# A gated graph network on one core: the first slot gets a program of its own

### What does this kernel compute?

```python
def reference(x, adj, w3_w, w3_b, u3_w, u3_b, w4_w, w4_b, w5_w, w5_b, u5_w, u5_b):   # x: 32 x 256 x 256, adj: 256 x 256
    h = jnp.maximum(_layernorm(x, axis=-1), 0.0)
    for _ in range(3):
        a = jnp.einsum('nm,bmd->bnd', adj, h)
        av = jnp.concatenate([a, a], axis=-1)          # in_mat and out_mat are both adj
        z = sigmoid(_lin(av, w3_w, w3_b) + _lin(h, u3_w, u3_b))
        r = sigmoid(_lin(av, w4_w, w4_b) + _lin(h, u3_w, u3_b))
        hv = tanh(_lin(av, w5_w, w5_b) + _lin(r * h, u5_w, u5_b))
        h = (1.0 - z) * h + z * hv
    return x + h
```

### What was edited?

Slot 0 is taken out of the common slot function and written out on each engine. In it: the x of group 0 is loaded in three pieces on two queues, and statistics and scale go by graph; ScalarE's ReLU writes the high part straight from x; GpSimd writes the centred, scaled rows ahead of their ReLU, and the readers (VectorE, ScalarE) apply the ReLU; GpSimd also folds w3 and w5 and adds the biases; group 1's state is turned by TensorE and takes no trip through DRAM; TensorE turns the later weights between products, and runs 12 idle turns of the identity twice. In slot 1, VectorE splits the aggregate ahead of its block transposes. The loop over the other slots keeps its operations; its semaphore counts move. Core of the diff:

```diff
-            load_x(0, 0)
-            load_mat("u3")
-            load_mat("w3")
+            sp.dma_start(x_in[0][:, 0], x_groups[0][:, 0, 0]).then_inc(first_x_loaded[0], 16)
+            sp.dma_start(x_in[0][:, NC:RC], x_groups[0][:, 1]).then_inc(first_x_loaded[1], 16)
+            load_mat("w4")
+            load_x(1, 1)
+            load_mat("w5")
...
+            def centre(n, s, part):                                   # GpSimd
+                pool.wait_ge(first_scale_done, n)
+                for rc in part:
+                    ins = nc.gpsimd.tensor_scalar(h0_rows[s][:, rc], x_in[s][:, rc], inv_std[s][:, rc:rc + 1],
+                                                  shift[s][:, rc:rc + 1], ALU.mult, ALU.add)
+                ins.then_inc(centred_done if n == 1 else h0_done, 1)
+            for b in range(GB):
+                half = range(NC * b, NC * (b + 1))
+                first_inv_std(b + 1, 0, half)
+                centre(b + 1, 0, half)
+            fold("w3")
+            fold("w5")
+            sum_biases()
+            first_inv_std(GB + 1, 1, range(RC))
+            centre(GB + 1, 1, range(RC))
...
+            act.dma_start(x_in[0][:, 1], x_groups[0][:, 0, 1]).then_inc(first_x_loaded[0], 16)
             act.dma_start(rows["adj"][:], adj.rearrange("(c p) k -> p c k", p=P)).then_inc(mat_loaded["adj"], 16)
-            act.dma_start(rows["w4"][:], ...)
+            act.dma_start(rows["u3"][:], ...)
...
             mat_hi(0)                                                 # ScalarE
+            first_nat_hi(0)
             mat_hi(1)
-            normalise(0, 0)
-            first_rows_hi(0, 0)
+            first_nat_hi(1)
             mat_hi(2)
...
+            relu_state_hi(0, cand_ps)
+            save_agg_hi(0)
+            mat_hi(3)
+            save_shared(0)
+            mat_hi(4)
+            relu_first_state(0, cand_ps)
+            mat_hi(5)
             act.wait_ge(bias_set, 4)
+            reset_gate(0)
+            act.wait_ge(h0_done, 2)
+            for b in range(GB):
+                part = slice(NC * b, NC * (b + 1))
+                nc.scalar.activation(nat_hi[1][:, part], h0_rows[1][:, part], ACT.Relu).then_inc(nat_hi_done, 1)
+            save_rh_hi(0)
+            relu_state_hi(1, r_ps)
+            z_sigmoids(0, 0)
+            z_sigmoids(0, 1)
+            relu_first_state(1, r_ps)
             run_slots(slot, act)
...
+                update(q - 1, back)                                   # VectorE, slot
+                if j == 1:
+                    save_agg_lo(q)
+                blocks_of_h(q - 1, back)
+                if j > 1:
+                    save_agg_lo(q)
...
             pe.wait_ge(identity_set, 1)                               # TensorE
+            keep_warm(WARM_TURNS)
             turn_mat(0)
             turn_mat(1)
+            keep_warm(WARM_TURNS)
+            pe.wait_ge(mat_hi_set, 1)
+            first_aggregate_hi(0)
             turn_mat(2)
+            pe.wait_ge(centred_done, 1)
+            turn_first_rows(0, 0, cand_ps)
+            first_aggregate_hi(1)
+            first_aggregate_lo(0)
             pe.wait_ge(h0_done, 1)
...
+            turn_first_rows(0, 1, cand_ps)
+            first_aggregate_lo(1)
             turn_mat(3)
+            pe.wait_ge(mat_lo_set, 2)
+            state_product(0, 0)
+            pe.wait_ge(agg_lo_done, 1)
             turn_mat(4)
+            pe.wait_ge(mat_lo_set, 3)
+            reset_product(0, 0)
+            pe.wait_ge(mat_lo_set, 4)
+            reset_product(0, 1)
             turn_mat(5)
+            for o in range(KC):
+                update_product(0, o)
+            pe.wait_ge(h0_done, 2)
...
+            for b in range(GB):
+                turn_first_rows(1, b, r_ps)
...
+            for o in range(KC):
+                open_cand(0, o)
             run_slots(slot, pe)
```

More of the change, by code:

```diff
@@ L123, in gated_graph_network @@
         x_loaded = [sem(f"x_loaded{s}") for s in range(STREAMS)]
+        first_x_loaded = [sem(f"first_x_loaded{b}") for b in range(GB)]
         residual_loaded = [sem(f"residual_loaded{s}") for s in range(STREAMS)]
@@ L128, in gated_graph_network @@
         identity_set = sem("identity_set")
-        folded_sum = sem("folded_sum")
+        folded_sum = {m: sem(f"{m}_folded_sum") for m in folded}
         mat_turned = sem("mat_turned")
@@ L133, in gated_graph_network @@
         bias_set = sem("bias_set")
+        first_stats_done = sem("first_stats_done")
+        first_mean_var_done = sem("first_mean_var_done")
+        first_var_eps_done = sem("first_var_eps_done")
+        first_inv_std_done = sem("first_inv_std_done")
+        first_scale_done = sem("first_scale_done")
+        first_nat_hi_done = sem("first_nat_hi_done")
+        centred_done = sem("centred_done")
         stats_done = sem("stats_done")
@@ L236, in _ @@
                 sp.sem_inc(stored[s], 16)
-            load_x(0, 0)
-            load_mat("u3")
-            load_mat("w3")
+            for semaphore, turns in ((h0_blocks_done, KC), (h0_spilled, SPILL), (h0_landed, TURN)):
+                sp.sem_inc(semaphore, turns)
+            sp.dma_start(x_in[0][:, 0], x_groups[0][:, 0, 0]).then_inc(first_x_loaded[0], 16)
[3 more added lines that the diff above has]
+            load_mat("w5")
             for n, b in enumerate((w3_b, u3_b, w4_b, w5_b, u5_b)):
                 sp.dma_start(bias_cols[:, n], b.rearrange("(p c) -> p c", c=KC)).then_inc(bias_loaded, 16)
-            load_x(1, 1)
-            load_mat("w5")
-            load_mat("u5")
             def turn_rows(p):
@@ L285, in slot @@
                     load_residual(STREAMS * i + (j - 3), j - 3, i)
-                if not first:
-                    turn_rows(q - 1)
+                turn_rows(q - 1)
                 if j in (4, 5) and more:
                     turn_first(STREAMS * i + (STREAMS + j - 4), j - 4)
-                if first:
-                    turn_first(1, 1)
-                if last_step and not first:
+                if last_step:
                     store(STREAMS * i + back, back)
@@ L311, in _, with fold, sum_biases @@
                                     base=0, pattern=[[-1, P]], channel_multiplier=1).then_inc(identity_set, 1)
-            def ln_scale(u, s):
-                pool.wait_ge(mean_var_done, u + 1)
+            def fold(m):
+                pool.wait_ge(mat_loaded[m], 16)
+                nc.gpsimd.tensor_tensor(rows[m][:, :, 0:D], rows[m][:, :, 0:D], rows[m][:, :, D:2 * D],
+                                        ALU.add).then_inc(folded_sum[m], 1)
+            def sum_biases():
+                pool.wait_ge(bias_loaded, 80)
+                for gate, (a, b) in enumerate(((0, 1), (2, 1), (3, 4))):
+                    nc.gpsimd.tensor_tensor(gate_bias[:, gate], bias_cols[:, a], bias_cols[:, b],
+                                            ALU.add).then_inc(bias_set, 1)
+                pool.wait_ge(bias_set, 3)
+                nc.gpsimd.tensor_tensor(gate_bias[:, 3], gate_bias[:, 0], minus_one[:, 0:KC],
+                                        ALU.mult).then_inc(bias_set, 1)
@@ L327, in _, with first_inv_std @@
-            with pool.Fori(1, ROUNDS) as i:
+            def first_inv_std(n, s, part):
+                pool.wait_ge(first_var_eps_done, n)
+                span = slice(part[0], part[-1] + 1)
+                nc.gpsimd.tensor_tensor(inv_std[s][:, span], var_eps[s][:, span], minus_half[:, span],
+                                        ALU.pow).then_inc(first_inv_std_done, 1)
+            def centre(n, s, part):
[4 more added lines that the diff above has]
+                ins.then_inc(centred_done if n == 1 else h0_done, 1)
@@ L328, in _ @@
+            for b in range(GB):
[7 more added lines that the diff above has]
+            centre(GB + 1, 1, range(RC))
+            with pool.Fori(0, ROUNDS - 1) as i:
                 for s in range(STREAMS):
@@ L360, in update_cand, with save_agg_hi, save_shared, reset_gate @@
                                          bias=gate_bias[:, 2, c:c + 1]).then_inc(cand_done, 1)
+            def save_agg_hi(q):
+                for c in range(KC):
+                    act.wait_ge(agg_mm, count(q, c))
+                    nc.scalar.activation(agg_hi[:, c], agg_ps[c][:], ACT.Copy).then_inc(agg_hi_done, 1)
+            def save_shared(q):
+                for c in range(KC):
+                    act.wait_ge(shared_mm, count(q, c))
+                    nc.scalar.activation(shared[:, c], z_ps[c][:], ACT.Copy).then_inc(shared_saved, 1)
+            def reset_gate(q):
+                for c in range(KC):
+                    act.wait_ge(r_pre_done, count(q, c))
+                    nc.scalar.activation(r_gate[:, c], r_gate[:, c], ACT.Sigmoid,
+                                         bias=gate_bias[:, 1, c:c + 1]).then_inc(r_done, 1)
+            def save_rh_hi(q):
+                for c in range(KC):
+                    act.wait_ge(rh_done, count(q, c))
```

(201 more changed lines are left out.)

85 lines of the change are left out of this document (41 added, 44 removed).

### What did one profiled run look like?

The page is one execution under the profiler, slowest core; times in us unless marked ns, Lnnn a source line. Parts: engine busy times, 40 slices in busy tenths (PEclk is TensorE's granted clock), DMA queues, the critical chain, the costliest instruction groups (busy, mean ns, idle before and its releaser), DMA issues.

```text
span 830.5 us, 12022 instructions
## 1 busy us (share of the span) xinstructions
PE 816.1 (98%) x4096; PEld 682.8 (82%) x4096; DVE 671.5 (81%) x1120; ACT 546.3 (66%) x940; POOL 38.0 (5%) x73
## 2 busy tenths in 40 slices
PE   5999999999999999999999999999999999999997
PEld 4788888888888888888888888888888888888886
DVE  5778788788888887888788887887888788887776
ACT  5667756676576766757676667665776667666664
POOL 1001000020001100011000110001100011000000
PEclk9999999999999999999999999999999999999999
DMA  4252343423533244323444334343343443433213
GB/s 164 58 160 88 102 126 101 151 76 101 152 114 114 76 126 152 125 77 93 128 133 126 94 89 145 105 129 106 114 126 101 126 126 99 129 87 112 82 52 101
DMA packets 71740, 92.73 MB, mean 112 GB/s; under 512 B 6576, under 2 KB 63152, under 8 KB 71728
## 3 DMA queue, kind: packets, MB, share of 16 engines
q1 hardware_dynamic: 71168, 91.65, 36.6%
q10 hardware_dynamic: 560, 0.92, 0.3%
HBM read 51.65 MB, written 40.89 MB: 111 GB/s over the span
## 4 chain that ended last, share of the span: by engine, by line
PE 93%; DVE 2%; ACT 1%; DMA 1%; POOL 0%; issue 0%; SPq 0%; DVEq 0%; POOLq 0%
PE cand_ps L616 10%; PE z_ps L616 10%; PE cand_ps L622 10%; PE z_ps L622 10%; PE z_ps L618 10%; PE cand_ps L618 10%; PE r_ps L622 5%; PE r_ps L616 5%; PE r_ps L618 5%; PE agg_ps L643 5%; PE agg_ps L642 5%; PE agg_ps L646 5%; DMA x_in<-in_x_dram 1%; ACT h_rows L341 1%; DMA h_t<-h_scratch 0%
## 5 line engine op out<-in xcount | busy, mean ns | idle before, releaser
L383 ACT ACTIVATE r_gate<-r_gate,gate_bias 128x512 f32<-128x512 f32 x96 | 68.7, 724 | 107.1 <-DVE r_gate L520 107.1
L520 DVE TENSOR_TENSOR r_gate<-r_ps,shared 128x512 f32<-128x512 f32 x96 | 65.3, 686 | 51.9 <-PE r_ps L622 51.8
L371 ACT ACTIVATE agg_hi<-agg_ps 128x512 fp32r<-128x512 f32 x96 | 57.3, 598 | 67.0 <-PE agg_ps L646 67.0
L642 PE MATMUL agg_ps<-adj_hi,nat_hi 128*128 128x256 f32 x384 | 98.6, 280 | 0.0
L643 PE MATMUL agg_ps<-adj_lo,nat_hi 128*128 128x256 f32 x384 | 98.3, 279 | 0.0
L480 DVE TENSOR_TENSOR cand<-z_gate,cand 128x512 f32<-128x512 f32 x94 | 64.7, 688 | 32.8 <-ACT cand L359 30.8
L359 ACT ACTIVATE cand<-cand_ps,gate_bias 128x512 f32<-128x512 f32 x94 | 63.1, 689 | 35.7 <-PE cand_ps L622 35.7
L380 ACT ACTIVATE shared<-z_ps 128x512 f32<-128x512 f32 x96 | 56.8, 593 | 43.9 <-PE z_ps L622 43.9
L529 DVE TENSOR_TENSOR rh_lo<-r_gate,rh_hi 128x1024 fp32r<-128x1024 f32 x48 | 58.8, 1225 | 24.2 <-ACT rh_hi L387 23.7
L616 PE MATMUL z_ps<-agg_hi,w_hi 128*128 128x512 f32 x192 | 75.9, 396 | 0.4 <-ACT shared L380 0.4
L618 PE MATMUL z_ps<-state_hi,u_lo 128*128 128x512 f32 x192 | 76.1, 396 | 0.0
(11 more groups left out here) (118 smaller groups left out, 1827.0 us busy)
## 6 DMA issues: line engine op xcount, KB each, us to landing
h_scratch<-h_blocks SPq DMA_DIRECT2D x248, 128.0 KB, 2.4
h_rows<-h_scratch SPq DMA_DIRECT2D x47, 512.0 KB, 3.3
x_in<-in_x_dram SPq DMA_DIRECT2D x16, 512.0 KB, 5.6
x_out<-in_x_dram SPq DMA_DIRECT2D x16, 512.0 KB, 4.5
h_t<-h_scratch SPq DMA_DIRECT2D x15, 512.0 KB, 3.3
out_dram<-x_out SPq DMA_DIRECT2D x15, 512.0 KB, 3.0
rows_w<-in_L_gnn_w_w_dram SPq DMA_DIRECT2D x2, 512.0 KB, 7.2
rows_w<-in_L_gnn_w_w_dram ACTq DMA_DIRECT2D x1, 512.0 KB, 6.0
```

What stands on the lines that cost most here:

```text
L371: nc.scalar.activation(agg_hi[:, c], agg_ps[c][:], ACT.Copy).then_inc(agg_hi_done, 1)
L383: nc.scalar.activation(r_gate[:, c], r_gate[:, c], ACT.Sigmoid, bias=gate_bias[:, 1, c:c + 1]).then_inc(r_done, 1)
L520: nc.vector.tensor_tensor(r_gate[:, c], r_ps[c][:], shared[:, c], ALU.add).then_inc(r_pre_done, 1)
L642: pe.matmul(dst, nat_hi[s][:, rc, cols_d], hi["adj"][:, c], start=c == 0, stop=False)
```

### What were the times without the change?

| what | before |
|---|---|
| time, median of 3 (lowest to highest) | 832.88 us (832.09 to 832.88) |
| the profiled execution: its time, its span | 832.35 us, 830.5 us |
| TensorE busy; VectorE; ScalarE; GpSimd | 816.1 us (98%); 671.5 (81%); 546.3 (66%); 38.0 (5%) |
| granted TensorE clock, mean | 1.00 |
| chain that ended last: share of TensorE | 93% |
| matmuls | 4096 |
| adj landed (TensorE's first turn starts); all 512 KB of group 0's x landed (statistics start) | 4.57 us; 5.60 us |
| four bn_stats, four bn_aggr of group 0; four ReLU passes (start) | 1.41 us, 0.38 us; 2.07 us (9.75) |
| trip of group 1 through DRAM: out, back | 28.25 for 2.43 us, 30.70 for 3.30 us |
| VectorE's split of group 1's state, then its update of slot 0 | 34.69; 35.98 us |

### What was predicted before the run?

TensorE was taken to bound the kernel. Start 9 + matmuls 23.3 + turns 4.2 + new waits 1.1 = 37.6 us at the point of 41.22, 3.6 us earlier: 829.3 us, range 826.0 to 832.0 us.

### Did it help?

The edit hardly moved the run time (-0.25%).

| | before | after |
|---|---|---|
| time, median (lowest to highest), 11 runs each | 832.58 us (832.09 to 832.88) | 830.66 us (828.23 to 832.39) |
| ratio of the times | | 0.9975, 95% interval 0.9967 to 0.9984 |
| the profiled execution: its time, its span | 832.35, 830.5 us | 830.99, 829.1 us |
| first useful matmul (first aggregate) | 15.97 us | 10.99 us |
| slot 1, first matmul of the second half of the w4 product ("the point") | 41.56 us | 40.36 us |

The account below looks back on a forecast made before the run.

Parts of the forecast that it names:

- TensorE bounds the kernel, and what is saved in the first 40 us is kept to the end.: Whole kernel: TensorE, busy 98% of the span, bounds it; time saved in the first 40 us is kept to the end.
- The first aggregate would start at about 9 us.: Slot 0, first graph: u3's turn and the idle turns ahead put the first aggregate at about 9 us, against 15.97.
- a start of 8 us: Slot 0: x near 4.6 us, half the statistics, a power, shift, ReLU piece and hand-offs allow the aggregate about 8 us.
- Turns behind the start would cost 4.2 us, new waits 1.1 us.: Behind the first aggregate: 16 weight and 16 row turns, about 0.13 us each, cost 4.2 us; new waits 1.1 us.
- The trip through DRAM leaves the path, and 1.9 us of gaps behind it and VectorE close.: Before slot 1's w4 product: about 1.9 us of gaps behind VectorE's late update and the DRAM trip; the trip's wait goes.
- GpSimd could hold TensorE by some 5 us.: Ahead of the candidate product: at half speed, GpSimd makes group 1's rows some 5 us late; time about 834 us.

### Why was the prediction right on the side and too large in size?

The forecast was 829.3 us, 3.6 us faster, in a range of 826.0 to 832.0; measured were 830.66 us, 1.9 us faster.

The main cause of the 1.9 us: TensorE's first useful matmul starts 4.98 us earlier (10.99 instead of 15.97 us), and 3.78 us of that is given back before the middle of slot 1's w4 product, because more work and a new wait now lie behind the start. There the kernel is 1.20 us ahead (40.36 against 41.56 us), and from there to the end both take the same 788.7 to 788.9 us. The profiled spans differ by 1.4 us, the medians by 1.9; the traces account for the 1.4.

That the start is the cause was shown by moving it with the rest of the change in place. Held at 15.43 us by 36 more idle turns (transposes of the identity whose result nobody reads), the kernel took 834.28 us; at 10.99 us, as the change has it, 830.66 us; at 8.01 us, with the transpose (turn) of the weight u3 put behind the first aggregate, 829.01 us. In all three traces the stretch from the same point of slot 1 to the end is 788.7 to 788.8 us.

The prediction said:

- *TensorE bounds the kernel, and what is saved in the first 40 us is kept to the end.* Right: see the constant 788.7 us.
- *The first aggregate would start at about 9 us.* This is the step that failed: 10.99 us. It added u3's turn and the idle turns to a start of 8 us as if they cost 1 us; with the wait for u3 they cost 3. The 8 us itself was sound: with u3's turn moved behind it, the aggregate began at 8.01 us. The rows were early (first statistics at 3.41 us, ReLU at 6.72), but u3 landed only at 7.64 us, its turn stands ahead of the aggregate in TensorE's queue, and the 12 idle turns behind it went at the slow spacing, 8.57 to 10.99 us. With the second block of idle turns left out the median was 829.53 us, 1.1 us lower; with u3's turn moved behind the aggregate it was 1.65 us lower. The intervals of these ratios to before (0.9951 to 0.9979 and 0.9946 to 0.9973) overlap that of the change (0.9967 to 0.9984); the traces, with starts at 7.82 and 8.01 us, carry the reading (in the first of them u3 had also landed 1.6 us earlier).
- *Turns behind the start would cost 4.2 us, new waits 1.1 us.* The sum was nearly right, its terms less so. By the starts in the timeline the turns took about 3.3 us; 0.96 us went in one wait, for group 1's rows; 0.76 us went because the first eight matmuls ran 0.21 us apart instead of 0.12; about 0.6 us went in small gaps where turns and products meet. Together 5.6 us against 5.3. The prediction had put the slow first matmuls at nothing.
- *The trip through DRAM leaves the path, and 1.9 us of gaps behind it and VectorE close.* The wait did go, but only about 1 us of these gaps stood there, ahead of slot 1's second half (40.62 and 41.22 us); about 0.5 us was a wait for ScalarE at 24.98 us, ahead of slot 0's w3 product, which stays when only the trip is taken out. In the kernel after TensorE waits at neither place. Taking out the trip is no gain by itself: the kernel before with only group 1's turn moved to TensorE took 833.38 us against 832.90. Eight more turns fill the gap: at the same point of slot 1 it was 0.1 us ahead (41.48 against 41.56 us), and 0.7 us fell behind later, for a reason that stays partly open.
- *GpSimd could hold TensorE by some 5 us.* A chunk of centred rows took 0.72 us on average where 0.6 was reckoned, a fold 1.34 us against 1.2. TensorE did wait for GpSimd, for 0.96 us. This wait moves with the start: the profile has it as 0.80 to 0.82 us in the kernel after and in all four variants of it, with first aggregates between 7.82 and 15.43 us. GpSimd is the end of a chain that begins with TensorE's own turns of group 0's rows and goes through VectorE's splits and statistics of group 1 (19.09 us), so an earlier start brings these rows earlier too.

The slow spacing is TensorE at its lower level: 256 columns in 0.21 us are 1.2 columns per nanosecond, 0.12 us nearly twice as many. The granted clock in the profile reads 1.00 in both stretches, but the first clock record in this trace stands at 12.48 us, so ahead of that it is the spacing that tells the level. Where a record covers such a stretch, with 48 idle turns in the second block, it reads 0.50, and 14 turns of 128 columns there took 2.91 us, against 41 in 4.15 us right behind it at 1.00. Ahead of the slow matmuls TensorE had run the first idle turns, waited 0.62 us for adj, turned it, waited 1.46 us for u3, turned it, and run the second idle turns; ahead of the fast ones at 8.01 us in the kernel with u3's turn moved it had run idle turns, adj's turn and idle turns with no wait for a transfer, and then waited 0.45 us for ScalarE. The Trainium skill, "TensorE: Matmul & The Clock Gate", section "Wait — 56ns, not 53.3ns?", has back-to-back matmuls of N columns start N / 1.2 GHz apart while the array is cold, that is at its lower level; for 256 columns an estimate from that is 0.213 us, and the trace agrees with its 0.21 us.

### What carries over to other kernels?

Where one engine is busy from its first useful instruction to the end, the time is that start plus what its queue holds: look for what stands ahead of that instruction in the queue, not only for what its operands wait for. A turn that needs a late transfer, or idle turns that bring the engine to full rate, belong where the engine would wait anyway; behind such a wait the idle turns cost more than they gave (2.4 us of queue for about 0.8 us). When a long wait is replaced by work on the bounding engine, count that work: here it was about as large as the wait.

### What did the runs show of the hardware that was not expected?

Three semaphore increments in front of a load on SyncE's queue moved that load by 0.17 us (0.88 to 1.05 us), and its 512 KB landed 1.35 us later (5.60 to 6.95 us, one execution of each), while ScalarE's queue had asked for adj at 0.76 and for w4 at 1.22 us. Of two kernels that differ in nothing but the place of these increments, one took 834.51 us (beside 832.73 of the kernel before) and the other 833.38 (beside 832.90). The Trainium skill, "DMA: Bandwidth & Descriptors", section "Issuing engines are not separate DMA queues", says that transfers started by different engines run on the same 16 DMA engines and interleave; the traces agree so far as a load with nothing ahead of it in its own queue landed later by eight times its delay; which transfers went ahead of it they don't show.

TensorE's slow spacing showed as a lower granted clock in one trace only. With 48 idle turns in the second block, TensorE waited 3.31 us for u3, up to 8.37 us, and within that wait the granted clock fell (columns as in the windows above):

```profile
4.46:7.87 3.41, 0.59 (x4) 0.35 (x4) 2.41 (x10) 1.69 (x3) 1.92 (x4) 1.00 0.92 307
7.87:11.28 3.41, 2.91 (x14) 2.92 (x15) 2.13 (x5) 1.57 (x3) 2.48 (x4) 0.50 1.06 397
11.28:15.43 4.15, 4.15 (x41) 4.15 (x39) 1.37 (x1) 0.00 (x0) 2.74 (x6) 1.00 0.23 55
```

In the kernel after the column reads 1.00 from 10.99 to 12.69 us as well, where matmuls stood 0.21 us apart. There its trace holds no clock record yet: the first begins at 12.48 us (14.62 us in the kernel before, 11.07 without the second block of idle turns, 14.94 without either, 6.78 with u3's turn moved), about where the spacing becomes fast in each, and ahead of its first record the column prints 1.00. So a 1.00 at the start of a kernel is to be checked against the spacing. Six of the eleven executions of the kernel after have a mean granted clock of 0.997, near the 0.996 of the trace with the recorded fall, where the profiled one has 0.999; whether the level fell during a wait in these six too is not shown.
